# Moving the shared experts' up step and input addition from VectorE to TensorE, ScalarE and GpSimd

## What was changed

VectorE keeps only the "list" turn of the first chunk. For an "up" turn, ScalarE copies the bank with the bias into `dtw_sb` (free after the first phase), which frees the bank, and GpSimd then multiplies that into the gate part in `hid`; the copy of the next up turn waits for the multiplication before it, as there is one buffer. For an "sdown" turn, TensorE adds the input by four products of `x0T` with the unit matrix into the same bank, behind the bias product and in the same slot, and ScalarE copies the bank into `xn0`. The load of `xn` into `xn0` (1 MB for each chunk) is gone, and the first product of a "sdown" turn waits for all four multiplications of its chunk. The tables of turns are not changed.

```diff
--- before.py
+++ after.py
@@ -56,7 +56,7 @@
 
 
 RING = BPC + 1
-BY_DVE = ("up", "sdown", "list")
+BY_DVE = ("list",)
 SIZE = {"y": 1, "w": 1, "hid": 1, "rdown": FT, "tok": 1, "rgate": 1 + G, "s": G, "gate": G, "up": G, "sdown": 1 + SH * FT,
         "skip": 1, "gelu": 0, "list": TOPK * TILES}
 
@@ -138,6 +138,8 @@
             if kind == "hid":
                 self.pool.setdefault(max(product, (1, 0)), []).append(turn)
                 product = (q + 1, 0)
+            if kind == "up":
+                self.pool.setdefault((place[0], 1) if place[1] < 3 else (place[0] + 1, 0), []).append(turn)
             if kind in ("tok", "list"):
                 self.pool.setdefault((q + 1, 1), []).append(turn)
             if kind == "rdown":
@@ -148,10 +150,10 @@
         assert free <= NS * 3
         if ("list",) in self.end:
             q = self.end[("list",)] // 3
-            later = (q + 1, "xT"), (q + 2, "xn")
+            later = (q + 1, "xT"),
         else:
             q = self.end[("y",)] // 3
-            later = (2, "f"), (q + 1, "xT"), (9, "xn"), (self.end["s", TS - 1] // 3 + 2, "s")
+            later = (2, "f"), (q + 1, "xT"), (self.end["s", TS - 1] // 3 + 2, "s")
         for at, what in later:
             self.sp.setdefault(at, []).append((what,))
 
@@ -381,7 +383,6 @@
         b_in = [sem(f"b_in{i}") for i in range(NPI)]
         d_in = [sem(f"d_in{i}") for i in range(G)]
         u_in = [sem(f"u_in{i}") for i in range(G)]
-        n_in = sem("n_in")
         exp_done = sem("exp_done")
         dbx_done = sem("dbx_done")
         scan_done = sem("scan_done")
@@ -401,6 +402,7 @@
         bank_freed = sem("bank_freed")
         gelu_done = sem("gelu_done")
         shared_gelu = sem("shared_gelu")
+        up_done = sem("up_done")
         product_done = sem("product_done")
         s_tail = sem("s_tail")
         s_kept = sem("s_kept")
@@ -546,12 +548,6 @@
                 elif kind == "xT":
                     sp.wait_ge(bank_filled, ORD[c, ("y",) if c else ("list",)] + 1)
                     sp.dma_start(x0T[:], xt_dram[c]).then_inc(xT_in, 16)
-                elif kind == "xn":
-                    if c:
-                        sp.wait_ge(f_out, c * 16)
-                    else:
-                        sp.wait_ge(bank_filled, ORD[c, ("list",)] + 1)
-                    sp.dma_start(xn0[:], xn_v[c]).then_inc(n_in, 16)
                 elif kind == "s" and c:
                     sp.wait_ge(bank_freed, ORD[c, ("s", TS - 1)] + 1)
                     sp.dma_start(s_v[c], s_sb[:]).then_inc(s_out, 16)
@@ -694,6 +690,11 @@
                             elif turn[0] == "tok" and block_of(turn, c) + 1 < BLOCKS:
                                 pool.wait_ge(bank_filled, ORD[c, turn] + 1)
                                 gather(block_of(turn, c) + 1)
+                            elif turn[0] == "up":
+                                pool.wait_ge(shared_gelu, c + 1)
+                                pool.wait_ge(bank_freed, ORD[c, turn] + 1)
+                                pool.tensor_tensor(hid[:, turn[1], turn[2], :], hid[:, turn[1], turn[2], :], dtw_sb[:],
+                                                   ALU.mult).then_inc(up_done, 1)
                             elif turn[0] == "hid" and (c, turn) in ORD:
                                 product(block_of(turn, c))
 
@@ -817,6 +818,15 @@
                     if at[0] == 0 and c > 1:
                         act.wait_ge(s_out, (c - 1) * 16)
                     act.activation(s_sb[:, at[0], :], ffn[:], ACT.Copy).then_inc(bank_freed, 1)
+                elif kind == "up":
+                    e, f = at
+                    if c or e or f:
+                        act.wait_ge(up_done, c * SH * FT + e * FT + f)
+                    act.activation(dtw_sb[:], ffn[:], ACT.Identity, bias=eb_sb[:, 1, e, f:f + 1]).then_inc(bank_freed, 1)
+                elif kind == "sdown":
+                    if at[0] == 0 and c:
+                        act.wait_ge(f_out, c * 16)
+                    act.activation(xn0[:, at[0], :], ffn[:], ACT.Copy).then_inc(bank_freed, 1)
                 elif kind == "gate":
                     e, f = at
                     act.activation(hid[:, e, f, :], ffn[:], ACT.Identity, bias=eb_sb[:, 0, e, f:f + 1])\
@@ -1070,17 +1080,6 @@
                 dve.wait_ge(bank_filled, ORD[c, turn] + 1)
                 if kind == "list":
                     dve.tensor_copy(tok_sb[:], ffn[:, 0:COLS]).then_inc(bank_freed, 1)
-                elif kind == "up":
-                    e, f = at
-                    dve.wait_ge(shared_gelu, c + 1)
-                    dve.scalar_tensor_tensor(hid[:, e, f, :], ffn[:], eb_sb[:, 1, e, f:f + 1], hid[:, e, f, :],
-                                             ALU.add, ALU.mult).then_inc(bank_freed, 1)
-                else:
-                    s = at[0]
-                    if s == 0:
-                        dve.wait_ge(n_in, c * 16 + 16)
-                    dve.tensor_tensor(xn0[:, s, :], ffn[:], xn0[:, s, :], ALU.add).then_inc(bank_freed, 1)
-
             def step(n):
 
                 c, q = divmod(n - 1, NS)
@@ -1296,7 +1295,10 @@
                 else:
                     rows = slice(at[0] * P, (at[0] + 1) * P)
                     if k == 0:
-                        op = pe.matmul(ffn[:], WT[:, rows], eb2_sb[:], start=True, stop=False)
+                        pe.wait_ge(up_done, (c + 1) * SH * FT)
+                        pe.matmul(ffn[:], WT[:, rows], eb2_sb[:], start=True, stop=False)
+                        for g in range(G):
+                            op = pe.matmul(ffn[:, g * P:(g + 1) * P], x0T[:, g, rows], eye_sb[:], start=False, stop=False)
                     else:
                         e, f = divmod(k - 1, FT)
                         op = pe.matmul(ffn[:], hid[:, e, f, rows], swd[e][:, f, :], start=False, stop=last)
```

## What the kernel has to compute

```python
xn = _layernorm(x, axis=-1)
s = _L0_attn_ref(xn, ...)          # scan: h = dA * h + dt * b * xt ; y = sum over n of h * c
g = _silu(_L0_ffn_ref(xn, ...))
x = x + s * g

def _experts_all(x, g, gb, w1, b1, w2, b2):
    y = jax.nn.gelu(jnp.einsum('bsd,edf->bsef', x, g) + gb, approximate=False)
    y = y * (jnp.einsum('bsd,edf->bsef', x, w1) + b1)
    return jnp.einsum('bsef,efd->bsed', y, w2) + b2
...
shared = jnp.sum(_experts_all(x, sg, sgb, sw1, sb1, sw2, sb2), axis=2)
return x + shared + routed
```

## Baseline

| | before |
|---|---|
| time, median of 3 runs | 3321.0 us (3319.9 to 3321.57) |
| profiled execution: its own time, span of its trace | 3318.79 us, 3316.9 us |
| TensorE (PE) busy, share of the span | 2964.6 us, 89% |
| VectorE (DVE) busy | 3047.3 us, 92% |
| ScalarE (ACT) busy | 2740.4 us, 83% |
| GpSimd (POOL) busy | 2630.2 us, 79% |
| chain that ended last | PE 56%, DVE 16%, issue 10%, ACT 9%, DMA 4%, POOL 3% |

### One profiled run, no edit

How to read it: one execution, slowest core, us unless ns; L and a number is a source line. 1 busy time by engine, 2 the same in 40 slices (tenths; PEclk the granted TensorE clock), 3 DMA queues, 4 the chain that set the end, 5 groups by cost and what they waited for, 6 DMA issues and landing times.

```text
span 3316.9 us, 54521 instructions
## 1 busy us (share of the span) xinstructions
PE 2964.6 (89%) x18212; PEld 2157.9 (65%) x18212; DVE 3047.3 (92%) x3019; ACT 2740.4 (83%) x4827; POOL 2630.2 (79%) x1276
## 2 busy tenths in 40 slices
PE   7948899999999999999999999999999999989960
PEld 5636666676677667776777667776767667667640
DVE  5689999998999899999999899998999899879976
ACT  6868888888889888988888888988888888888851
POOL 1038878897889888988888788988889888878775
PEclk9979999999999999999999999999999999999985
DMA  6643322533354334433353334543353334434379
GB/s 248 249 160 122 95 83 93 174 100 106 118 168 129 107 107 148 150 112 111 118 173 117 96 121 132 160 129 106 120 164 112 109 111 151 147 120 135 99 258 355
DMA packets 188837, 465.46 MB, mean 140 GB/s; under 512 B 19757, under 2 KB 20269, under 8 KB 184339
## 3 DMA queue, kind: packets, MB, share of 16 engines
q1 hardware_dynamic: 177043, 424.29, 39.2%
q0 software_dynamic: 11520, 37.76, 3.4%
HBM read 383.32 MB, written 78.65 MB: 139 GB/s over the span
## 4 chain that ended last, share of the span: by engine, by line
PE 56%; DVE 16%; issue 10%; ACT 9%; DMA 4%; POOL 3%; SPq 1%; DVEq 0%; ACTq 0%; POOLq 0%
DVE h L1097 13%; PE hT L1320 13%; PE hT L1326 9%; PE FP L1275 7%; PE FP L1295 5%; PE hT L1342 5%; PE FP L1326 4%; ACT ch L860 4%; PE FP L1302 2%; PE FP L1289 2%; PE FP L1273 2%; POOL dbx L660 2%; PE hT L1203 2%; DVE yacc L1107 2%; PE FP L1284 2%
## 5 line engine op out<-in xcount | busy, mean ns | idle before, releaser
L660 POOL TENSOR_TENSOR dbx<-spl,bbc 128x1024 f32<-128x1024 f32 x1024 | 2400.8, 2363 | 488.1 <-DVE h L1097 401.9
L1097 DVE TENSOR_TENSOR_SCAN h<-dA,state,dbx 128x512 f32<-128x512 f32 x2048 | 2473.7, 1265 | 84.6 <-ACT dA L854 79.0
L854 ACT ACTIVATE dA<-sp,A 128x512 f32<-128x512 f32 x2048 | 1406.3, 688 | 222.7 <-DVE h L1097 217.2
L860 ACT ACTIVATE ch<-hT,cc 128x512 f32<-128x512 f32 x1536 | 1041.2, 678 | 155.6 <-PE hT L1320 69.2
L1320 PE MATMUL hT<-eye_sb,h 128*128 128x128 f32 x6144 | 941.0, 276 | 39.4 <-ACT ch L860 31.1
L1320 PEld LDWEIGHTS hT<-eye_sb,h 128*128 128x128 f32 x6144 | 727.2, 142 | 261.8 <-ACT ch L860 208.6
L1326 PEld LDWEIGHTS hT<-eye_sb,ch 128*128 128x128 f32 x4096 | 471.6, 142 | 363.8 <-ACT ch L860 187.0
L1326 PE MATMUL hT<-eye_sb,ch 128*128 128x128 f32 x4096 | 574.2, 278 | 97.0 <-ACT ch L860 96.2
L1107 DVE SCALAR_TENSOR_TENSOR yacc<-hT,cc,yacc 128x512 f32<-128x512 f32 x504 | 372.1, 738 | 59.1 <-PE hT L1320 57.7
L1342 PE MATMUL hT<-eye_sb,h 128*128 128x128 f32 x2048 | 348.2, 280 | 51.1 <-DVE h L1097 46.3
L1275 PE MATMUL FP<-wgu,xgT 128*128 128x512 f32 x640 | 319.7, 602 | 0.0
(11 more groups left out here) (207 smaller groups left out, 1979.9 us busy)
## 6 DMA issues: line engine op xcount, KB each, us to landing
bbc<-bt_scratch SPq DMA_DIRECT2D x512, 256.0 KB, 3.8
wgu<-in_ew SPq DMA_DIRECT2D x160, 512.0 KB, 3.8
wd<-in_ew SPq DMA_DIRECT2D x40, 512.0 KB, 4.0
xpw_sb<-in_ew SPq DMA_DIRECT2D x40, 512.0 KB, 3.8
y_scratch<-yo SPq DMA_DIRECT2D x80, 256.0 KB, 4.5
h<-in_x SPq DMA_DIRECT2D x8, 1024.0 KB, 8.5
spl<-u_scratch SPq DMA_DIRECT2D x32, 256.0 KB, 3.8
sp<-d_scratch SPq DMA_DIRECT2D x32, 256.0 KB, 3.6
```

What stands on the lines that cost most here:

```text
L660: pool.tensor_tensor(dbx[:, k % 2, at, :], spl[:, at, :], bbc[:, k, :].unsqueeze(1).to_broadcast([P, 2, T]), ALU.mult).then_inc(dbx_done, 1)
L854: act.activation(dA[g % 2][:], sp[:, g, :], ACT.Exp, scale=A[:, g, n % NS:n % NS + 1])\
L860: act.activation(ch[:, s - 1, :], hT[0 if s == 3 else s - 1][:], ACT.Copy, scale=cc[:, c * TS + s, q:q + 1]).then_inc(ch_done, 1)
L1097: dve.tensor_tensor_scan(h[:, n % 2, g, :], dA[g % 2][:], dbx[:, n % 2, g, :], state[:, g, begin:begin + 1], ALU.mult, ALU.add).then_inc(s ...
```

## Forecast, written ahead of the run

No engine had room to spare in a usual chunk; TensorE, 56% of the chain, was taken to end most steps and VectorE the rest. The terms -15 + 19 + 4 + 2 = +10 us gave 3331 us, range 3303 to 3362.

## On the chip

The edit cost 1.0% of the run time.

The changed kernel takes 3355.61 us (3354.0 to 3357.03) against 3321.28 us for the kernel before: a ratio of 1.0105, with a 95% interval of 1.0092 to 1.0118. That is 34 us more. The profiled execution has a span of 3352.2 us, 35.3 us above the one before.

A forecast was written before the change was run, and what follows sets the result against it.

The forecast's parts named there:

- VectorE's relief: Up steps and sdown additions: 45.4 us of work leaves VectorE, of which a third, 15 us, was credited as saved.
- TensorE's products: Sdown turns: four products each, 0.89 us for four, 28.5 us over 32 turns; two thirds counted, 19 us slower.
- ScalarE's copies: Up and sdown turns: 41 us of copies between the `ch` copies TensorE awaits; a tenth charged, 4 us slower.
- GpSimd: 2 us were charged: Up turns: GpSimd gets 32 multiplications and must await ScalarE's copies; 2 us slower.

## Review

### Why the direction was right and the size too small

The forecast was 3331 us, 10 us slower, as a sum of four terms: -15 for VectorE, +19 for TensorE, +4 for ScalarE and +2 for GpSimd. Its range, 3303 to 3362 us, held the measured 3355.61, but near the upper end: the two large terms were both wrong to the same side. In what follows, a step is the work for one of the 64 states of a chunk of tokens; the up and sdown turns are the up and down products of the shared experts, four of each in a chunk, which are laid into these steps.

**The main cause.** The kernel lost 34 us (3321.28 to 3355.61) because TensorE's four products, which add the input in each of the 32 sdown turns, were put into steps in which TensorE is busy from end to end (in the third chunk 5.98 of 5.98 us in the step of the last of them, and 5.56 of 5.72 us at the least). Each of these steps grew by 0.89 to 0.94 us in the usual chunks. With these products added to the kernel before, and VectorE still taking out the up and sdown turns (its addition of the input replaced by a copy that took as long), it took 26.9 us more; with these products alone taken from the changed kernel, it took 30.3 us less. By the ratios to the kernel before it is 28 us either way. Almost nothing came back for it: five of the eight VectorE instructions that left the third chunk had stood in steps that TensorE filled, or nearly (7.04 of 7.23 us).

**VectorE's relief: the step that failed.** The prediction took VectorE's 45.4 us and credited a third, 15 us, because its long steps would also push back the transposes behind them. It was worth almost nothing. With only the up steps taken from VectorE, a usual chunk went from 366.02 to 365.61 us, and the kernel did not get faster (3323.65 against 3320.79 us). With both steps taken away and no new product on TensorE it took 3325.27 us. The reason is seen by step, not by chunk. In the third chunk, in the step in which VectorE took out the second sdown turn, TensorE was busy for 5.63 of 5.63 us, and so was VectorE; afterwards VectorE had 5.47 us of work, TensorE 5.64, and the step took 5.64. VectorE sets the pace in the light steps. One of the kernel before, without a moved turn (start to end, length, busy us with instructions of PE, PEld, DVE, ACT and POOL, clock, DMA):

```profile
1280.62:1286.00 5.38, 4.35 (x34) 3.66 (x34) 5.38 (x6) 4.85 (x10) 4.42 (x3) 1.00 0.72 248
```

There VectorE is busy for all of 5.38 us, TensorE for 4.35, and the change takes nothing away.

Where VectorE was full and did lose work, two things were seen. In the first chunk, whose steps hold less work for TensorE, the time came back: with only the up steps moved, the step behind one of them fell from 5.96 to 5.38 us, and the first chunk by 1.0 us. Before,

```profile
448.18:454.14 5.96, 5.20 (x32) 3.59 (x32) 5.96 (x7) 4.57 (x9) 4.62 (x3) 1.00 0.40 149
```

and with only the up steps moved:

```profile
449.30:454.68 5.38, 4.98 (x32) 3.61 (x32) 5.38 (x6) 4.55 (x9) 5.38 (x4) 1.00 0.51 166
```

In the usual chunks it did not, in the step in which VectorE took out the first sdown turn. In the third chunk this step was, in the kernel before,

```profile
1224.00:1230.00 6.00, 5.03 (x34) 3.59 (x32) 6.00 (x7) 4.93 (x10) 4.70 (x4) 1.00 0.13 44
```

and in the changed kernel:

```profile
1229.92:1235.93 6.01, 5.03 (x34) 3.58 (x32) 5.31 (x5) 5.28 (x11) 4.62 (x4) 1.00 0.12 44
```

VectorE lost 0.69 us there, and the scan behind the removed addition's place now waits 0.70 us, where VectorE had no idle time before, for an exponential that ScalarE makes behind its new copy (start us, us, instruction, idle before and releaser):

```profile
1232.81 0.60 ACT L829 ACTIVATE xn<-FP 128x512 f32<-128x512 f32 x1 [0.36 <-PE FP L1304]
...
1234.76 1.28 DVE L1096 TENSOR_TENSOR_SCAN h<-dA,state,dbx 128x512 f32<-128x512 f32 x1 [0.70 <-ACT dA L864]
```

What the relief would be worth in that step without ScalarE's copy was not tried. The prediction had the main evidence in hand: the chain of the third chunk held one of the eight VectorE instructions in question, for 0.67 us, while the bias products of all four sdown turns stood on it as TensorE's (1217.84 and 1318.67 us in the rows read for the prediction, and these two; start us, us, what):

```profile
1248.14 1.05 PE FP L1299 x2
...
1309.18 1.05 PE FP L1299 x2
```

The Trainium skill, page "Perfetto Trace Analysis", section "Identifying the Most-Contended Engine", says to take the engine with the highest occupancy and to optimize it first (with a caveat for TensorE's busy share). This case's trace does not bear that out as a forecast: VectorE had the highest share, 92%, and 45 us less of its work bought no time. The section "Optimization Strategy" of the same page of the Trainium skill says that the engine may change between regimes; that agrees, with the regimes here being single steps of 5.4 to 6.3 us.

**TensorE's products: right cause, too small.** The price of 0.89 us for four, read from four other products of the same form in the kernel before, was right: steps grew by 0.89 to 0.94. But only two thirds of the 28.5 us, 19, were counted, with no row given for the third that was left out; measured were 26.9 us when they were added and 30.3 when they were taken away. No discount was called for: in the third chunk the chain of the kernel before ran through the bias products of all four sdown turns, in whose slots they were put.

**ScalarE's copies: near in size, wrong in kind.** A tenth of their 41 us, 4 us, was charged, as ScalarE had 46 us of idle time in a chunk. The cost sits almost wholly in one place. With TensorE's products in both and the up steps on VectorE, the kernel took 3355.14 us where ScalarE copied the sdown turns out and 3347.71 us where VectorE did, 7 us less, and the traces show 0.86 us on the last step of a chunk wherever ScalarE has the copy (7.17 us), and none where VectorE has it (6.31). Over the six usual chunks that is 5.2 of the 7 us. In that step ScalarE also empties the chunk's output banks and starts the next chunk's exponentials. Its timeline in the changed kernel (start us, us, instruction, idle before and releaser):

```profile
1335.18 0.69 ACT L864 ACTIVATE dA<-sp,A 128x512 f32<-128x512 f32 x1
1336.18 0.60 ACT L829 ACTIVATE xn<-FP 128x512 f32<-128x512 f32 x1 [0.30 <-PE FP L1304]
1336.67 0.68 ACT L870 ACTIVATE ch<-hT,cc 128x512 f32<-128x512 f32 x1
1337.24 0.60 ACT L850 ACTIVATE zT<-FP 128x512 f32<-128x512 f32 x1
```

ScalarE waits 0.30 us for the sdown turn's last product and then copies, and all behind it comes later; VectorE's next scan waits 2.16 us for an exponential where it had waited 0.66. Of the other copies in the usual chunks, the one of the first sdown turn costs 0.15 us in the step behind it, and besides uses up what VectorE gained (above); the rest cost nothing that the steps show.

**GpSimd: 2 us were charged, and a few us is what was seen.** With only the up steps moved, which puts copies on ScalarE and multiplications on GpSimd, the kernel took 2.9 us more, with an interval of 0.3 to 6.6. GpSimd's part of it was not measured by itself. In the trace the usual chunks were no longer than before, and the last chunk 2.3 us longer. There VectorE waits longer for ScalarE's exponentials (7.4 us in the stretch that holds the last up turns, against 1.3 before), while ScalarE itself waits 1.8 us for the up products that it has to copy.

**What stays open.** In the full change the last chunk is 8.6 us longer, with only the up part 2.3, with only the sdown part 2.7, with the products alone 3.3, and without them 0.4 shorter. Why the two parts together cost more there was not isolated; part of it may be the spread from one execution to the next, since steps of the last chunk far from the changed turns also moved between kernels, by about 2 us. Nor was it tried to put the products into a light step, where TensorE is free for a microsecond; that it would be cheaper there is argued from the windows, not shown.

### What to carry to other kernels

Where two engines are both over 90% busy, ask for each step (or tile) that the change touches which one is full in it. Here, work taken from an engine in steps that another one filled was worth nothing, however high its share of the whole span, and work added to the full one was paid in full. Where the relieved engine is the full one, ask also whether the work's new place delays what that engine waits for next: in one step 0.69 us came off VectorE, and a 0.70 us wait for ScalarE took its place. Look also at the one step where the chain changes hands, such as the end of a chunk: a single 0.60 us copy cost 0.86 us there, and at most 0.15 us elsewhere in the usual chunks.

### What the runs showed of the hardware that was not expected

VectorE's plain copy of a 128x512 bank of PSUM took 677 ns, and the addition of a second operand from SBUF to the same bank 679 ns: the addition cost nothing beyond the copy. ScalarE's plain copy of the same bank took 599 ns. The Trainium skill, page "VectorE: DVE Perf Modes", section "Why PSUM operands drop a tier", says that a 32-bit operand in PSUM holds any operation to the basic rate; these two numbers agree.

GpSimd's multiplication of 128x512 took 1278 ns where VectorE's multiplication with the bias added had taken 740, straight from PSUM.

Four products with 128 columns took 0.89 us on the chain of the kernel before, and the steps that got four of them grew by 0.89 to 0.94 us. One product of the same 32-bit kind with 512 columns took 0.86 us on the chain of the kernel before, and four transposes of 128 columns 0.44. So an addition by the unit matrix cost about what a whole further term of a sum over 512 columns would, and twice a transpose of the same blocks.
